# Layer 1 experts of a two-layer adaLN model: blocks of 428 slots in tiles of 107 rows, in place of 432 and 108

### What is the reference?

```python
capacity = int(CAP_RATIO * N * K / E) + 1          # 1.25 * 4096 * 2 / 8 + 1 = 1281
...
keep = rank < capacity
slot = jnp.minimum(rank, capacity - 1)
dispatched = jnp.where(keep[:, None], xf[token_id], 0.0)
buf = jnp.zeros((E, capacity, H), x.dtype).at[flat_e, slot].add(dispatched)
h = jax.nn.silu(jnp.einsum('ech,ehf->ecf', buf, w1))
out_buf = jnp.einsum('ecf,efh->ech', h, w2)
pair_out = out_buf[flat_e, slot] * keep[:, None].astype(x.dtype)
combined = jnp.sum(pair_out.reshape(N, K, H) * k_probs[..., None], axis=1)
return combined.reshape(B, T, H) + x
```

### What was edited?

An expert gets 1284 slots in place of 1296. Blocks have 428 slots in place of 432, and tiles 107 rows in place of 108, so each matmul, activation and copy of a block has 428 columns, and each load and store of a block goes to or from 107 partitions. The number of blocks, matmuls and transfers stays. `slots1` is rounded up to a multiple of 128 rows, which gives 10,368 rows as before.

```diff
-BLK1, RT1 = 432, 108
+BLK1, RT1 = 428, 107
 NB1 = -(-CAP // BLK1)
 SLOTS1 = NB1 * BLK1
+ROWS1 = -(-E * SLOTS1 // P) * P
...
-        slots1 = nc.dram_tensor("slots1", (E * SLOTS1, D), F32)
+        slots1 = nc.dram_tensor("slots1", (ROWS1, D), F32)
...
-            for name, rows, total in (("slots0", SPARE0 * BLK0, E * STRIDE0 + SPARE0 * BLK0), ("slots1", E * SLOTS1, E * SLOTS1)):
+            for name, rows, total in (("slots0", SPARE0 * BLK0, E * STRIDE0 + SPARE0 * BLK0), ("slots1", ROWS1, ROWS1)):
```

### What did one profiled run look like?

One profiled execution on the slowest core, in us unless ns is written; L12 is line 12 of the kernel. 1 busy time (PEld: TensorE's weight loads), 2 busy tenths in 40 slices (PEclk: granted clock), 3 DMA queues, 4 the chain that ended last, 5 costly groups with the idle time before them and its releaser, 6 DMA issues. The chain is left out here.

```text
span 2067.9 us, 26650 instructions
## 1 busy us (share of the span) xinstructions
PE 1651.2 (80%) x9056; PEld 1307.5 (63%) x9056; DVE 1272.9 (62%) x2641; ACT 865.1 (42%) x1492; POOL 637.5 (31%) x426
## 2 busy tenths in 40 slices
PE   5989798966999699999999446542499999999870
PEld 2435353414888588888888225442399999989870
DVE  4767676775666567777776588885234343343455
ACT  1674757562333244444444234432245343443320
POOL 4002020001444433444442665545211110111246
PEclk8979898986989889999999756655699999999985
DMA  8400000000111444444442511101212222122225
GB/s 298 175 1 1 0 0 0 1 1 31 41 41 42 161 150 147 142 142 152 152 152 82 174 41 41 41 23 69 89 42 87 75 92 75 44 82 76 77 71 165
DMA packets 116800, 169.32 MB, mean 82 GB/s; under 512 B 9960, under 2 KB 84584, under 8 KB 116592
## 3 DMA queue, kind: packets, MB, share of 16 engines
q1 hardware_dynamic: 104432, 134.75, 19.8%
q0 software_dynamic: 12288, 33.57, 5.0%
HBM read 106.10 MB, written 62.18 MB: 81 GB/s over the span
## 5 line engine op out<-in xcount | busy, mean ns | idle before, releaser
L2094 PE MATMUL ex_gp<-ex_hT,w_part 128*128 128x432 f32 x1152 | 249.9, 372 | 28.3 <-DVE ex_aT L2200 24.9
L2094 PEld LDWEIGHTS ex_gp<-ex_hT,w_part 128*128 128x128 f32 x1152 | 222.7, 196 | 44.1 <-DVE ex_aT L2200 30.8
L2123 PE MATMUL ex_yp<-ex_aT,w_part 128*128 128x432 f32 x1152 | 231.5, 359 | 0.0
L2152 ACT ACTIVATE ex_gp<-ex_gp 128x432 f32<-128x432 f32 x192 | 99.7, 519 | 297.7 <-PE ex_gp L2094 297.7
L2123 PEld LDWEIGHTS ex_yp<-ex_aT,w_part 128*128 128x128 f32 x1152 | 214.7, 188 | 9.0
L2200 DVE TENSOR_TENSOR ex_aT<-ex_gp,ex_aT 128x432 fp32r<-128x432 f32 x192 | 114.0, 606 | 135.4 <-ACT ex_aT L2156 135.4
L2060 POOL TENSOR_TENSOR w_part<-staging_all,w_part 128x2048 fp32r<-128x2048 f32 x14 | 63.9, 4582 | 377.6 <-ACT w_part L2148 377.6
L1955 DVE TENSOR_TENSOR ex_aT<-ex_a,ex_aT 128x512 fp32r<-128x512 f32 x92 | 160.0, 1739 | 2.3
L1893 PE MATMUL ex_dd<-ex_w_part,ex_aT 128*128 128x256 f32 x1104 | 143.4, 286 | 1.6
L1882 PE MATMUL ex_gp<-ex_hT,ex_w_part 128*128 128x512 f32 x552 | 142.3, 393 | 2.1 <-DVE ex_hT L1944 2.1
L1882 PE MATMUL ex_up<-ex_hT,ex_w_part 128*128 128x512 f32 x552 | 141.4, 392 | 0.0
(11 more groups left out here) (362 smaller groups left out, 3352.5 us busy)
## 6 DMA issues: line engine op xcount, KB each, us to landing
slots<-zero SPq DMA_DIRECT2D x70, 256.0 KB, 3.8
staging_all<-L_ffn_w SPq DMA_DIRECT2D x16, 1024.0 KB, 9.7
ex_rows<-slots SPq DMA_DIRECT2D x23, 512.0 KB, 4.0
y<-ex_ysb SPq DMA_DIRECT2D x23, 512.0 KB, 3.0
ex_rows<-slots SPq DMA_DIRECT2D x24, 432.0 KB
y<-ex_ysb SPq DMA_DIRECT2D x24, 432.0 KB
staging_all<-L_ffn_gate_w SPq DMA_DIRECT2D x12, 512.0 KB, 4.8
staging_all<-L_ffn_up_w SPq DMA_DIRECT2D x12, 512.0 KB, 5.7
```

Of the source, the lines that this page charges most:

```text
L2094: mm = pe.matmul(gp[f % NA][:, 0:BLK], w_part[s // NB1 % 2][:, pw, c:c + P], hT[:, ph, k, :], start=k == 0 and q == 0, stop=k == KD - 1 an ...
L2123: mm = pe.matmul(yp[j][:, 0:BLK], w[:, pw, c:c + P], aT[:, pa, k, :], start=k == 0 and q == 0, stop=k == FK - 1 and q == 2)
L2152: act.activation(gp[f % NA][:, 0:BLK], gp[f % NA][:, 0:BLK], ACT.Silu).then_inc(a_ready, 1)
```

### How fast was the old version?

| | us |
|---|---|
| median of 3 runs | 2057.64 |
| lowest, highest | 2053.59, 2067.12 |
| the profiled execution's own time | 2069.64 |
| span in its profile | 2067.9 |

### What was predicted before the run?

It took one DMA engine's transfers, alternating with the down projection, to bound layer 1's experts: 22 x (68 - 20.5) = 1,045 us plus about 45 unhidden, 2,058 + 1,090 = about 3,140 us, range 2,850 to 3,340.

### Faster or slower?

The kernel now needs 38.3% more time.

| | before | after |
|---|---|---|
| median, us | 2,057.72 (4 runs) | 2,851.0 (4 runs) |
| lowest to highest, us | 2,053.59 to 2,067.12 | 2,845.69 to 2,853.31 |
| span of the profiled execution, us | 2,067.9 | 2,851.4 |

The changed kernel takes 1.3828 times as long, 95% interval 1.3799 to 1.3857: about 790 us more.

A forecast was written before the change was run, and what follows sets the result against it.

The forecast's parts named there:

- The number of engines goes by divisors: Layer 1 block loads and stores: the largest number up to 16 dividing the rows sets the engines, 12 for 108, one for 107.
- Transfers and down projection alternate: Layer 1 experts: next block's transposes wait for the load, ahead of the present down projection; 13.4 + 47 + about 3 = 63 us.
- the price of a transfer on one engine: A block's store and load: 856 packets of 1 KB at 54.7 ns each take about 47 us on one engine.
- 3 us for issue and landing: In each step of layer 1's experts, about 3 us added to the 47 us of the store and load.
- TensorE's part of a step: From a block's transposes to the issue of its store, 13.4 us, read from the trace before the change.
- the falling clock: With TensorE mostly waiting its clock falls (0.5 to 0.7), put at 5 us more a step, 63 to 68 us.
- the step that was replaced: A layer 1 block before the change, put at 20.5 us and subtracted from 68 us in each of 22 steps.
- The transfers outside the steps: The first two loads and the last store, unhidden, put at about 45 us.
- The gain in columns: Layer 1 matmuls: 4 columns in 432 worth about 4 us over 2,304 matmuls, giving 2,053 us if transfers stayed on many engines.

### Why was the prediction right in direction and cause, and too large?

**The cause: 107 rows put each transfer on one DMA engine.** The changed kernel took 2,851 us in place of 2,058, and its transposes waited 762 us for row loads in place of 42. With only the transfers cut into 96 and 11 rows, and blocks still of 428 columns, it took 2,063 us and waited 41.5. With the block of before and its transfers cut into 107 rows and 1 row, it took 2,848 us (one run) and waited 765. So the loss is in the row count of the transfers and not in the tiles' shape.

**The number of engines goes by divisors.** The prediction read 12 engines for 108 rows from a DMA share of 0.75 and concluded one for 107, a prime. The runs agree: 0.07 for 107 rows, 0.19 to 0.20 for 111 (3 engines), 0.39 while loading 114 (6). The trace doesn't number the engines, but the loads' rates go the same way: 23, 71, 138 and 274 GB/s for 107, 111, 114 and 108 rows are as 1 to 3.1, 6.0 and 11.9. The Trainium skill, "DMA: Bandwidth & Descriptors", section "Why a DMA increments its semaphore by 16 and not by 1", gives the rule as the largest number up to 16 that divides the slowest dimension of both sides of the transfer. These shares agree with it.

**Transfers and down projection alternate.** The prediction had the load queue behind the store, and the down projection stand behind the transposes that wait for the load. The trace of the changed kernel shows it: 15.9 us from a block's transposes to the store's issue, 39.3 us from there to the next block's transposes, and TensorE idle for the last 29.6 us of it.

**The step that failed is the price of a transfer on one engine.** The prediction forecast 3,140 us (its own terms add up to 3,148), with a range from 2,850; the measured 2,851 us lies at its very bottom, and two of the four runs lie below it. It put the store and load at 47 us, by 54.7 ns a packet, a mean taken while 12 engines ran. With 3 us for issue and landing, which no row showed, that was 50 us in each step, a step being the time from one block's transposes to the next block's. The chip took 39.3 us: 37.9 for the packets, from the start of the first to the end of the last, and 1.4 for the rest. That is 10.7 us too much in each of 22 steps, 235 us. One engine alone moves a packet of 1 KB in 43 ns storing and 45 ns loading (windows of 14 and 12 us amid the store and the load). With 12 engines, the trace of the kernel before has these two windows, the first storing, the second loading:

```profile
1722.00:1724.00 2.00, 2.00 (x12) 1.92 (x11) 1.09 (x2) 1.56 (x4) 0.00 (x0) 1.00 0.74 197
1724.60:1725.60 1.00, 1.00 (x7) 0.96 (x6) 0.61 (x1) 0.78 (x3) 0.00 (x0) 1.00 0.78 274
```

Over 12 engines that is 62 ns a stored and 45 ns a loaded packet. The loads kept their price; a stored packet was dearer on 12 engines than on one, for a reason that no run shows. The mean of both hid it. Taking the two directions apart would still have given 46 us: no row before the change showed a store on one engine, so the range should have reached down to the load's price for both, 428 x 2 x 45 ns = 38.5 us.

**Smaller terms.** TensorE's part of a step was put at 13.4 us plus 5 for the falling clock; it took 15.9, which is 55 us less over 22 steps. While TensorE waited the granted clock was 0.50, the lower of its two levels (1.2 GHz), and the 8 transposes behind the wait took 1.69 us in place of 0.90; but the 48 matmuls of the projection took 11.51 us in place of 9.66, far from double, and the next ones ran at the speed of before. And the step that was replaced is 21.8 us in the mean, not 20.5, since every third one, in which the next expert's weights are prepared, took 23.0 to 24.6 us and the last 29.0: 29 us over 22 steps. The transfers outside the steps, put at 45 us, were 36. So of 306 us too much (1,090 forecast, 784 in the span), 268 lie in the new step, 68 us forecast and 55.8 measured in the mean, 29 in the step that it replaced, and 9 outside.

**The gain in columns.** The 4 us that the prediction gave to 1% fewer columns are not seen in the time: with 428 columns and the transfers cut into 96 and 11 rows the ratio to the kernel before is 1.0021, interval 0.9999 to 1.0043.

### What carries over to other kernels?

Before changing a tile's row count, look for the largest number up to 16 that divides it, and check by the DMA share of a window (engines used / 16): here one row less in a tile, 108 to 107, cost 790 us. A row count without a large divisor can be mended by cutting the transfer: 96 rows and 11 in place of 107 gave the whole loss back. When fewer engines will carry a transfer, its price per packet on many engines is no price for one: take stores and loads apart, and keep the range open where no row has a lone engine.

### What did the runs show of the hardware that was not expected?

SyncE itself is held while it issues to one engine: a load's issue behind a store took 14.3 us on SyncE with 107 rows, 2.8 us with 111, and 0.3 us with 108 and 114. TensorE shows no wait for anything that SyncE issued later, the rows apart.

Stores don't scale with engines in any simple way. By the times of their packets a whole store of a block took 18.9 us on one engine (107 rows), 8.1 on three (111), 5.8 on six (114) and 2.2 to 2.5 on twelve (108): 44, 55, 76 and 60 to 68 ns for a packet on its engine. The first half of a pair's packets is taken as the store here. Loads in windows of 1 to 12 us stayed at 43 to 45 ns, 23, 71, 138 and 274 GB/s. Why a stored packet is dearest with six engines stays open; no run tells the number of engines from the rows and addresses that each of them gets.
